# Five half-tiled visits to the quads of heads, three rotating FFN weight buffers, and attention values in four array tiles

### Which function is being tuned?

```python
x = x + gru(cond, x)                                  # 64 x 64 x 512
x1 = ln(x) * (1 + scale1) + shift1
q, k, v = split(x1 @ qkv_w + qkv_b)                   # 16 heads of 128
a = softmax(q k^T / sqrt(128)) v @ out_w + out_b
r = x + gate1 * a
x2 = ln(r) * (1 + scale2) + shift2
r = r + gate2 * (gelu(x2 @ ffn_w1 + ffn_b1) @ ffn_w2 + ffn_b2)
out = x + r
```

### What was edited?

Attention goes over eight half-visits (`HALVES`) of five visits (`VISITS`): quad 2 is visited twice, once for tiles 0 to 3 and last for tiles 4 to 7, so tiles 0 to 3 have their last output projection in half-visit 5 of 0 to 7 and their second LayerNorm runs beside half-visit 6. The number of units is the same; the weights of quad 2 are loaded and split once more per group (eight more 512 KB chunks: Q, K, V, O in two parts each). The special tail with LayerNorm between its units is gone. FFN quarters run in the order of `QUARTERS`, with weights in rotating buffers `wq`, `wo`, `wv`. The gates of the last two tiles move from VectorE to GpSimd. The first block has one V unit before its scores, with the V weights split during the first projections, and the next group's first LayerNorm begins one slot earlier. In `pv`, each matmul of 64 rows by 128 columns becomes two of 64 by 64. The waits and places of splits follow the new order.

```diff
-    HURRY = TILES - 2
+    VISITS = (0, 1, 2, 3, 2)
+    HALVES = ((0, 0), (0, 1), (1, 0), (1, 1), (2, 0), (3, 0), (3, 1), (4, 1))
+    BLOCKS = [(v, 2 * hf + mm) for v, hf in HALVES for mm in range(2)]
+    QUARTERS = ((0, 0), (1, 0), (0, 1), (1, 1), (2, 0), (2, 1), (3, 0), (3, 1))
...
+        for i, (v, hf) in enumerate(HALVES):
+            new = i == 0 or HALVES[i - 1][0] != v
+            for mm in range(2):
+                m = 2 * hf + mm
+                ahead = [("P", g, i + 1, 4 * mm + j) for j in range(4)] if i + 1 < len(HALVES) else []
+                values = [("V", g, v, 2 * m), ("V", g, v, 2 * m + 1)]
+                outs = [("O", g, prev[0], 2 * prev[1] + j) for j in range(2)] if prev else []
                 if prev:
                     yield from [("pv", g, *prev)]
-                yield from [("score", g, q, m)]
+                else:
+                    yield values.pop(0)
+                yield ("score", g, v, m)
                 if prev:
                     yield ("lower", g, *prev)
-                yield ("soft", g, q, m)
-                late = []
-                if m == 0:
-                    side = [[]] + split(g, ("V", q), 0, 1)
-                elif m == 1:
-                    side = split(g, ("O", q), 0, 1)
-                    if last:
-                        late = [[]] + split(g, ("F1", 0), 0, 1)
-                    else:
-                        late = split(g, ("Q", q + 1), 0) + split(g, ("K", q + 1), 0)
-                elif m == 2:
-                    side = [] if last else [[]] + split(g, ("Q", q + 1), 1) + split(g, ("K", q + 1), 1)
+                yield ("soft", g, v, m)
+                side, late = [], []
+                if new and mm == 0 and v and ahead:
+                    side = [[]] + split(g, ("V", v), 0, 1)
+                elif new and mm == 1:
+                    side = split(g, ("O", v), 0, 1)
+
+                if mm == 1 and i + 2 < len(HALVES) and HALVES[i + 2][0] != HALVES[i + 1][0]:
+                    late = split(g, ("Q", HALVES[i + 2][0]), 0) + split(g, ("K", HALVES[i + 2][0]), 0)
+                if mm == 0 and i + 1 < len(HALVES) and HALVES[i + 1][0] != v:
+                    late = split(g, ("Q", HALVES[i + 1][0]), 1) + split(g, ("K", HALVES[i + 1][0]), 1)
+                if i == 6 and mm == 1:
+                    late = [[]] * 3 + split(g, ("V", 4), 0, 1)
+                if i == 7:
+                    late = [[]] + split(g, ("F1", 0), mm)
+                ln = ln_slots(g, 2, [2 * mm, 2 * mm + 1]) if i == 6 else []
+                if ahead:
+                    yield from mix(ahead[:3], ln[:3], side)
+                    yield ("turn", g, v, m)
+                    yield from mix(ahead[3:] + values + outs, ln[3:], late)
                 else:
-                    side = []
-                yield from mix(ahead[:3], side)
-                yield ("turn", g, q, m)
-                yield from mix(ahead[3:] + values + outs, late)
-                if m == PAIRS - 1 and not last:
-                    yield ("bv", g, q + 1)
-                prev = (q, m)
-        yield from [("pv", g, *prev), ("lower", g, *prev)]
-
-    def tail_block(g, m, values, outs):
-
-
-        q, a, b = QUADS - 1, 2 * m - 4, 2 * m - 3
-
-        def ln(what, t):
-            return what, g, 2, t
-        if m == 2:
-            yield from [ln("gate", a), ln("gate", b)]
-        yield from [("pv", g, q, m - 1), ln("norm", a), ("score", g, q, m), ln("scale", a), ("lower", g, q, m - 1),
-                    ln("norm", b), ("soft", g, q, m), ln("scale", b), values[0], outs[0], ln("lturn", a), ln("shift", a),
-                    ("turn", g, q, m), ln("halve", a), outs[1], ln("gate", a + 2), ln("gate", b + 2), ln("lturn", b),
-                    ln("shift", b), values[1], ln("halve", b)]
+                    for slot in side:
+                        yield from slot
+                    yield from values
+                    yield ("turn", g, v, m)
+                    yield from mix(outs, late)
+                if new and i + 1 < len(HALVES) and mm == 1 and HALVES[i + 1][0] != v:
+                    yield ("bv", g, HALVES[i + 1][0])
+                elif not new and mm == 1 and i + 1 < len(HALVES):
+                    yield ("bv", g, HALVES[i + 1][0])
+                prev = (v, m)
+        yield from [("gate", g, 2, 4), ("gate", g, 2, 5), ("pv", g, *prev), ("lower", g, *prev)]
...
     def ffn(g):
...
+        outs = [("O", g, len(VISITS) - 1, TILES - 2 + i) for i in range(2)]
+        yield from ln(4, "norm")
+        yield from mix(fp(0, 0) + outs,
+                       [ln(4, "scale") + ln(5, "norm"), ln(4, "lturn", "shift") + ln(5, "scale"),
+                        ln(4, "halve") + ln(5, "lturn", "shift"), ln(5, "halve"), ln(6, "gate"), ln(7, "gate")],
+                       [[]] + split(g, ("F2", 0), 0, 1))
+        yield from mix(fo(0, 0) + fp(1, 0),
+                       [ln(6, "norm"), ln(6, "scale"), ln(6, "lturn", "shift") + ln(7, "norm"),
+                        ln(6, "halve") + ln(7, "scale"), ln(7, "lturn", "shift"), ln(7, "halve")],
+                       [[]] + split(g, ("F1", 1), 0) + [[]] + split(g, ("F1", 1), 1))
+        yield from fp(0, 1)
+        yield from mix(fo(0, 1) + fo(1, 0), split(g, ("F2", 1), 0, 1) + [[], []] + split(g, ("F1", 2), 0, 1))
+        yield from fp(1, 1)
+        for t in range(FIN):
+            yield ("finload", g, t)
+        yield from mix(pairs(fp(2, 0), fo(1, 1)), [[], []] + split(g, ("F2", 2), 0, 1))
+        yield from mix(pairs(fp(2, 1), fo(2, 0)), [[], []] + split(g, ("F1", 3), 0, 1))
+        ln1 = [] if last_group else ln_slots(g + 1, 1, [0, 1, 2, 3])
+        yield from mix(pairs(fp(3, 0), fo(2, 1)), [[], []] + split(g, ("F2", 3), 0, 1), [[]] * 6 + ln1[:1])
+        side = [] if last_group else [[]] * 5 + split(g + 1, ("Q", 0), 0)
+        yield from mix(pairs(fp(3, 1), fo(3, 0)), [x for slot in ln1[1:5] for x in (slot, [])], side)
...
+        side = split(g + 1, ("K", 0), 0) + split(g + 1, ("Q", 0), 1) + split(g + 1, ("K", 0), 1)
+        yield from mix(fo(3, 1), ln1[5:], side)
...
-        yield from mix([("P", g, 0, j) for j in range(8)], ln_slots(g, 1, [4, 5, 6, 7]))
+        yield from mix([("P", g, 0, j) for j in range(8)], ln_slots(g, 1, [4, 5, 6, 7]),
+                       [[]] * 3 + split(g, ("V", 0), 0) + [[]] + split(g, ("V", 0), 1))
...
+        F1_IN, F2_IN = (wq, wo, wv, wq), (wv, wq, wo, wv)
...
-                            for s in range(2):
-                                keys = slice(s * T, (s + 1) * T)
-                                last = nc.tensor.matmul(ps_pv[s][:, (i * HQ + hd) * T:(i * HQ + hd + 1) * T],
-                                                        v_sb[i][keys, hd * P:(hd + 1) * P], pT[keys, x:x + T],
-                                                        start=True, stop=True)
+                            to = slice((i * HQ + hd) * T, (i * HQ + hd + 1) * T)
+                            for half in range(2):
+                                d = hd * P + half * T
+                                for s in range(2):
+                                    keys = slice(s * T, (s + 1) * T)
+                                    last = nc.tensor.matmul(ps_pv[s][half * T:(half + 1) * T, to],
+                                                            v_sb[i][keys, d:d + T], pT[keys, x:x + T],
+                                                            start=True, stop=True)
```

More of the change, by code:

```diff
@@ L551, in attention @@
         prev = None
[L552 to L560, removed]
-                    prev = (q, m)
-                    continue
+        for i, (v, hf) in enumerate(HALVES):
[5 more added lines that the diff above has]
+                outs = [("O", g, prev[0], 2 * prev[1] + j) for j in range(2)] if prev else []
@@ L604, in ffn @@
-    def ffn(g):
[L605 to L616, removed]
-        last_group = g == GROUPS - 1
[L618 to L640, removed]
@@ new lines, in attention, with fp, fo, ln @@
+                if new and i + 1 < len(HALVES) and mm == 1 and HALVES[i + 1][0] != v:
[4 more added lines that the diff above has]
+        yield from [("gate", g, 2, 4), ("gate", g, 2, 5), ("pv", g, *prev), ("lower", g, *prev)]
+    def ffn(g):
+        last_group = g == GROUPS - 1
+        def fp(f, hf):
+            return [("Fp", g, f, hf, m) for m in range(HQ)]
+        def fo(f, hf):
+            return [("Fo", g, f, hf, i) for i in range(HQ)]
+        def ln(t, *what):
+            return [(w, g, 2, t) for w in what]
+        def pairs(a, b):
+            return [u for pair in zip(a, b) for u in pair]
+        outs = [("O", g, len(VISITS) - 1, TILES - 2 + i) for i in range(2)]
[19 more added lines that the diff above has]
+        yield from mix(pairs(fp(3, 1), fo(3, 0)), [x for slot in ln1[1:5] for x in (slot, [])], side)
+        for t in range(FIN):
+            yield ("fin", g, t)
@@ L641, in ffn @@
         if last_group:
             for i in range(HQ):
```

(169 more changed lines are left out.)

### Where does the old version spend its time?

One profiled execution on the slowest core, in us unless ns is written; L12 is line 12 of the kernel. 1 busy time (PEld: TensorE's weight loads), 2 busy tenths in 40 slices (PEclk: granted clock), 3 DMA queues, 4 the chain that ended last, 5 costly groups with the idle time before them and its releaser, 6 DMA issues.

```text
span 3202.3 us, 43965 instructions
## 1 busy us (share of the span) xinstructions
PE 3097.4 (97%) x17680; PEld 2564.3 (80%) x17680; DVE 1547.0 (48%) x2560; ACT 1021.5 (32%) x1780; POOL 508.1 (16%) x665
## 2 busy tenths in 40 slices
PE   7999999996999999999999999999999999999999
PEld 6888888884888878878888787788877878888787
DVE  5666666664333364353333635433355353433732
ACT  4333333332322233332222333322223332222332
POOL 2333333321000040030000302100031040000402
PEclk9999999997999999999999999999999999999999
DMA  6111111114111132231111323210122241111221
GB/s 206 38 36 38 40 37 37 37 29 101 53 57 43 30 99 63 73 127 42 43 54 47 93 87 94 83 43 31 43 80 74 78 128 44 53 43 44 92 80 59
DMA packets 155578, 206.59 MB, mean 65 GB/s; under 512 B 24944, under 2 KB 90992, under 8 KB 155376
## 3 DMA queue, kind: packets, MB, share of 16 engines
q1 hardware_dynamic: 142752, 202.04, 20.7%
q10 hardware_dynamic: 12624, 1.75, 0.4%
HBM read 178.30 MB, written 25.43 MB: 64 GB/s over the span
## 4 chain that ended last, share of the span: by engine, by line
issue 65%; POOL 6%; PE 3%; DMA 2%; SPq 0%; DVE 0%; ACT 0%; POOLq 0%; DVEq 0%
PE ps_u L1164 3%; POOL y L954 2%; DMA gt<-gate_dram 2%; POOL y L928 1%; POOL rstd L942 1%; POOL y L957 1%; DMA res_dram<-xr 1%; POOL y L931 1%; POOL shift_by L945 0%; POOL veps L938 0%; POOL xr L948 0%; SPq L844 0%; POOL less_mean L939 0%; DMA xr<-res_dram 0%; DMA kT<-gate_dram 0%
## 5 line engine op out<-in xcount | busy, mean ns | idle before, releaser
L1164 PE MATMUL ps_u<-xnT_hi,wq_hi 128*128 128x512 f32 x1024 | 411.2, 402 | 17.6 <-DVE xnT_lo L1153 17.6
L1164 PE MATMUL ps_u<-xnT_hi,wq_lo 128*128 128x512 f32 x1024 | 402.4, 393 | 0.0
L1164 PE MATMUL ps_u<-xnT_lo,wq_hi 128*128 128x512 f32 x1024 | 401.7, 392 | 0.0
L1020 ACT CAST at_hi<-ps_pv 128x512 fp32r<-128x512 f32 x128 | 68.5, 587 | 604.5 <-PE ps_pv L1249 604.5
L928 POOL TENSOR_TENSOR y<-y,gt 128x512 f32<-128x512 f32 x24 | 33.7, 1404 | 1419.7 <-DVE y L1103 1392.8
L1164 PE MATMUL ps_u<-wo_hi,at_hi 128*128 128x512 f32 x640 | 251.3, 393 | 6.2 <-DVE at_lo L1084 6.0
L1058 DVE TENSOR_TENSOR v<-ps_u,bv 128x512 f32<-128x512 f32 x128 | 88.4, 690 | 334.4 <-PE ps_u L1164 334.4
L1164 PE MATMUL ps_u<-wo_hi,at_lo 128*128 128x512 f32 x640 | 249.3, 389 | 0.0
L1164 PE MATMUL ps_u<-wo_lo,at_hi 128*128 128x512 f32 x640 | 249.0, 389 | 0.0
L1164 PEld LDWEIGHTS ps_u<-xnT_hi,wq_hi 128*128 128x128 f32 x1024 | 194.2, 190 | 61.6 <-issue 14.2
L1164 PEld LDWEIGHTS ps_u<-xnT_hi,wq_lo 128*128 128x128 f32 x1024 | 194.0, 189 | 42.0
(11 more groups left out here) (174 smaller groups left out, 6641.8 us busy)
## 6 DMA issues: line engine op xcount, KB each, us to landing
raw<-in_L_cond_qkv_w_dram SPq DMA_DIRECT2D x96, 512.0 KB, 3.6
raw<-in_L_cond_ffn_w_dram SPq DMA_DIRECT2D x64, 512.0 KB, 3.7
xr<-res_dram SPq DMA_DIRECT2D x64, 256.0 KB, 2.8
raw<-in_L_cond_out_w_dram SPq DMA_DIRECT2D x32, 512.0 KB, 3.6
x_res<-in_x_dram SPq DMA_DIRECT2D x128, 64.0 KB, 2.3
res_dram<-xh SPq DMA_DIRECT2D x128, 64.0 KB, 2.0
gt<-gate_dram SPq DMA_DIRECT2D x64, 128.0 KB, 3.2
res_dram<-xr SPq DMA_DIRECT2D x32, 256.0 KB, 2.0
```

Of the source, the lines that this page charges most:

```text
L1020: nc.scalar.copy(to[:, :, s, :], ps_pv[s][:].rearrange("p (x t) -> p x t", t=T)).then_inc(s_at_hi, 1)
L1164: last = nc.tensor.matmul(bank(st)[:], a(ha, k), w(hw, k), start=(k == 0 and i == 0), stop=(k == KC - 1 and i == 2))
```

### What were the times without the change?

| what | value |
|---|---|
| time, median of 3 (lowest to highest) | 3203.91 us (3200.21 to 3205.97) |
| the profiled execution: own time, span | 3204.95 us, 3202.3 us |
| TensorE busy (matmul) | 3097.4 us, 97% of the span |
| TensorE weight load busy | 2564.3 us, 80% |
| VectorE, ScalarE, GpSimd busy | 48%, 32%, 16% |
| mean granted TensorE clock | 0.988 |
| DMA | 206.59 MB, mean 65 GB/s |

### What happened to the run time?

Run time went down by 3.3%.

| what | before | after |
|---|---|---|
| time, median | 3204.25 us (4 runs, 3200.21 to 3205.97) | 3098.43 us (4 runs, 3097.73 to 3099.83) |
| span of the profiled execution | 3202.3 us | 3095.9 us |
| TensorE busy | 3097.4 us, 97% | 3026.2 us, 98% |
| VectorE, ScalarE, GpSimd busy | 1547.0, 1021.5, 508.1 us | 1562.6, 1052.5, 527.3 us |
| mean granted TensorE clock | 0.988 | 0.993 |

The ratio of after to before is 0.9672, 95% interval 0.9655 to 0.9689: 106 us faster.

What follows compares the result with a forecast made beforehand. TensorE was taken to bound the kernel, so only its idle time and the values' matmuls could move the end: 3204 - 23 (tails) - 12 (boundaries) - 5 (values) = 3164 us, range 3120 to 3200 us.

Steps and rivals of the forecast that it cites:

- the values' term: Attention values' matmuls as 64 narrow records: 1.85 us a block taken, down from 1.93 us, -5 us in the sum.
- The tails: Groups' tails: LayerNorm of tiles 0 to 3 beside projections removes nearly all idle and clock loss, 4 x 5.9 = 23 us.
- The boundaries: Group boundaries: V unit before the scores and earlier LayerNorm save about 4 of 6.3 us, three times, 12 us.
- What bounds the kernel: Whole kernel: TensorE bounds it, 97% busy; eight extra weight chunks per group, their copies and subtractions lie off the path.
- the case that four tiles overlap twice as well: Attention values: four array tiles overlap twice as well as the scores' two, 1.08 us a block, -54 us.
- The slower end: Attention values: narrow matmuls do not overlap, 60 ns each, 3.86 us a block, +124 us, about 3293 us; chance of slower 0.14.

### Why was the prediction wrong: the values' matmuls were mis-sized?

The kernel went from 3204.25 to 3098.43 us. The forecast was 3164 us, in a range of 3120 to 3200 us. The main cause has two halves that runs separated: the attention values in four array tiles of 64 x 64, and the removal of TensorE's idle time and clock dips at the groups' tails and boundaries by the new order. With the new order but the old values of 64 x 128 the kernel took 3154.7 us; with the four tiles alone in the old order 3156.5 us. The four tiles on top of the new order give 56 us, the order alone 48 us. Of the 66 us between forecast and result, the values' term missed 49, the tails' 11 and the boundaries' 6.

**What bounds the kernel: right.** The prediction said that TensorE bounds it and that the eight extra weight chunks per group lie off the path. ScalarE rose by 31 us of busy time, VectorE by 16 us, DMA by 18 MB, and TensorE waited for split weights 1.5 us in the whole kernel.

**The values: the term that failed.** The prediction took the scores' matmuls, 34 ns per record on two tiles with a stationary operand of 64 columns, as the likely pace of the new ones. It named 1.08 us a block (-54 us) for the case that four tiles overlap twice as well, but put 1.85 us and -5 us into the sum, with no row and no reason for that value. Measured are 1.09 us a block and -54 us. The order of the loops decides: over four tiles in turn a record costs 17 ns, over two row tiles 29 ns, on one tile 52 ns (3098.4, 3150.3 and 3243.8 us for the same matmuls). The step from 52 to 29 ns changes the row tile and the PSUM bank together, and no run told these apart; the step from 29 to 17 ns is the column tiles'. Twice the records at a third of the cost each make the gain. With two row tiles in turn, the narrow matmuls would have brought next to nothing (1.84 us a block against 1.94 us of the old ones), which is close to what the prediction had for the four. It read the pace of two tiles as a price of the shape.

The Trainium skill, TensorEngine Tiling (Array Packing), Key Properties, says that different tiles can load weights and multiply in parallel; the three orders agree, 52 ns for one tile against 29 and 17 ns. Its section Instruction Overhead gives each matmul about 60 cycles, an estimate of 25 ns at 2.4 GHz; here the records follow each other at 17 ns, and a matmul of the program, which leaves two of them, at 34 ns. So the runs contradict it as a floor on the interval between records that change tiles, and not as one per matmul of the program.

**The tails: right in mechanism, too small.** The prediction gave them 4 x 5.9 = 23 us from one stretch of 20 us. The whole tail of a group had more gaps: 1.3 us before an output projection, twice 0.8 us before values, and 2.7 to 3.5 us before LayerNorm's transposes, in all about 26 us in four tails, of which about 2 us are left; the clock's dips there came to another 10 us. Together 34 us, read from the traces. The second LayerNorm of the first half now runs beside a half-visit that still has projections, and a tail has no wait over 0.5 us. The waits and the clock show this in the traces of before and after; no run put the tails back alone.

**The boundaries: right in mechanism, too small.** Predicted 12 us, measured 18 us: with the first block's V unit, the earlier LayerNorm and the order of the splits put back, the kernel took 3116.7 us, with the 4.3 us wait for a halved tile and the clock dips at three boundaries returned. The prediction let part of the wait stay because VectorE was 75% busy there and got two splits more; it took 4 us a boundary for waits and dips together. The traces before and after show 11.7 of 19.6 us of idle time gone at the three boundaries, and all 6.8 us of the dips.

**The slower end: did not come.** The case of 60 ns for each narrow record needed matmuls that do not overlap. Even with all of them on one tile in a row it is 52 ns and 3243.8 us, which is slower than before; the kernel avoids it only by the order of its two inner loops.

Apart from these, the parts are not quite additive: in the old order the shorter values gave 46 us and not 54, since the wait for the attention output in the tails grew from 6.0 to 11.3 us and that for normalized tiles from 37.8 to 38.8 us.

### What carries over to other kernels?

A small matmul's price is that of the sequence it stands in: look at how many array tiles the sequence goes round, not only at the shape, and put the loops that change the array tile innermost, rows and columns both. Before sizing a gap, sum all gaps of the stage and add what the granted clock loses in the microseconds behind each; here the clock gave 17 us beside the 35 us of idle time. A step that shortens the bounding engine's work in a stage that waits on other engines returns part of its gain until the order covers the chain.

### What did the hardware show beyond that?

The weight of the clock: in the kernel before, seven gaps of 2.7 to 4.3 us in tails and at boundaries each were followed or accompanied by a granted clock between 0.50 and 0.98 for one to three stretches of 5 us, worth 1.7 to 3.5 us each, while the gaps of 0.8 and 1.3 us were not.

A dip without any gap: in the run with the old 64 x 128 matmuls, one row tile at a time, TensorE had no recorded wait between 820 and 1170 us, and its granted clock still fell right behind a block's values in some blocks and not in others. Two stretches of 4 us of that run, the first with the scores behind such a block, the second with those behind the next block:

```profile
1008.00:1012.00 4.00, 4.00 (x40) 3.43 (x40) 1.73 (x3) 1.39 (x3) 0.00 (x0) 0.59 0.00 0
...
1036.00:1040.00 4.00, 4.00 (x48) 3.48 (x48) 2.19 (x4) 1.71 (x3) 0.00 (x0) 1.00 0.01 4
```

Its scores took 1.91 us where the clock was down and 1.08 us where it was not. Its mean clock was 0.980 against 0.993, about 0.013 x 3280 = 43 us, which covers the 39 us that the longer blocks leave open. Why some blocks were hit was not tried. With 64 x 64 matmuls on one tile in a row, a block of the same length (3.34 us), the mean clock was 0.994.

The Trainium skill, TensorE: Matmul & The Clock Gate, Part 3, says that a weight load overlaps running matmuls only when its row group differs. The step from 52 to 29 ns, by going to and fro between two row groups, agrees with it, though the two row groups also wrote to two PSUM banks. The scores alternate two column tiles of 128 rows alone, at 34 ns a record, but no run kept them on one.
